# Attention, layer norm and gated low-rank FFN on 8 cores: the maxima's upper and lower parts on GpSimd, and the row maxima and read-outs reordered on VectorE

## The edit

GpSimd makes the two parts of the maxima (`pool_parts`), in the same order as its clearings. The combination of four tiles' maxima is its own function (`dve_rows`), called one block later. The reciprocals of a step's finished tiles (`dve_tile_sum`) stay at the third block of the step, and the products (`dve_tile_out`) go to the fourth. The scratch tile `masked` has two buffers.

```diff
@@ pool_program
+    pool.wait_ge(s["kinit_p"], 4)
+    for q in range(2):
+        pool_parts(pool, v, s, 0, q)
     for h in range(H):
         for t in ORDER:
+            if h + 1 < H and t == ORDER[3]:
+                pool_parts(pool, v, s, h + 1, 0)
             n = h * NS + LAST[t]
             w = v["P"][n % RING]
             pool.wait_ge(s["ex"], n + 1)
...
+        if h + 1 < H:
+            pool_parts(pool, v, s, h + 1, 1)
...
+def pool_parts(pool, v, s, h, q):
+    n = 2 * h + q
+    four = slice(4 * q, 4 * q + 4)
+    negm = v["negm"][h % 2][:, four]
+    pool.wait_ge(s["m_red"], n + 1)
+    if n >= 2:
+        pool.wait_ge(s["mr_mm"], n - 1)
+    parts = v["mt"][q].rearrange("p (r t w) -> p r t w", t=16, w=2)[:, :, 0:4]
+    whole = negm.rearrange("p t -> p () t").broadcast_to((128, 4, 4))
+    pool.tensor_copy(parts[:, :, :, 0], whole).then_inc(s["m_hi"], 1)
+    pool.wait_ge(s["m_hi"], n + 1)
+    pool.tensor_tensor(parts[:, :, :, 1], whole, parts[:, :, :, 0], op=ALU.subtract).then_inc(s["m_lo"], 1)
@@ dve_program
     for u in range(NS):
         dve_maxima(dve, v, s, 0, u)
+        if u == LAST[ORDER[3]]:
+            dve_rows(dve, v, s, 0, 0)
         if u == LAST[ORDER[3]] + 1:
             dve_turned(dve, v, s, ("m", 0, None))
     for h in range(H + 1):
         for i in range(NS if h < H else STEP):
             if h + 1 < H:
                 dve_maxima(dve, v, s, h + 1, i)
+            if i == 0 and h < H:
+                dve_rows(dve, v, s, h, 1)
+            if i == LAST[ORDER[3]] + 1 and h + 1 < H:
+                dve_rows(dve, v, s, h + 1, 0)
             for unit in WORK.get((h, i), []):
                 if unit[0] == "m":
                     dve_turned(dve, v, s, unit)
             if i % STEP == 2 and h * NS + i >= STEP:
+                for t in ENDS[i // STEP - 1]:
+                    dve_tile_sum(dve, v, s, h if i >= STEP else h - 1, t)
+            if i % STEP == 3 and h * NS + i >= STEP:
                 for t in ENDS[i // STEP - 1]:
                     dve_tile_out(dve, v, s, h if i >= STEP else h - 1, t)
@@ dve_maxima
-    if u == 0 and h >= 1:
-        dve.wait_ge(s["m_red"], 2 * h)
+    if u == 0 and h >= 2:
+        dve.wait_ge(s["m_red"], 2 * h - 2)
...
-    if u in (LAST[ORDER[3]], LAST[ORDER[7]]):
-        ...
-        dve.wait_ge(s["mx"], n + 1)
-        dve.reduce_max(negm[:, four], ...).then_inc(s["m_red"], 1)
-        dve.wait_ge(s["m_red"], n2 + 1)
-        ...
-        dve.tensor_copy(parts[:, :, :, 0], whole).then_inc(s["m_hi"], 1)
-        dve.wait_ge(s["m_hi"], n2 + 1)
-        dve.tensor_tensor(parts[:, :, :, 1], whole, parts[:, :, :, 0], op=ALU.subtract).then_inc(s["m_lo"], 1)
+def dve_rows(dve, v, s, h, q):
+    pm, negm = v["pm"][h % 2], v["negm"][h % 2]
+    four = slice(4 * q, 4 * q + 4)
+    dve.wait_ge(s["mx"], h * NS + LAST[ORDER[4 * q + 3]] + 1)
+    if h >= 2:
+        dve.wait_ge(s["m_lo"], 2 * h + q - 3)
+    dve.reduce_max(negm[:, four], pm.rearrange("p (t k) -> p t k", k=8)[:, four, :], axis=AX,
+                   negate=True).then_inc(s["m_red"], 1)
@@ the read-out, split
-def dve_tile_out(dve, v, s, h, t):
+def dve_tile_sum(dve, v, s, h, t):
     pv = ...
     dve.wait_ge(s["pv"], h * NS + (LAST[t] // STEP + 1) * STEP)
     dve.reciprocal(v["rcp"][:, t:t + 1], pv[:, 128:129]).then_inc(s["fin_rcp"], 1)
+
+def dve_tile_out(dve, v, s, h, t):
+    pv = ...
     dve.wait_ge(s["fin_rcp"], h * NT + POS[t] + 1)
```

More of the change, by code:

```diff
@@ L237, in layout @@
     v["pick"] = m("pick_sb", 202 * KB + 512, 1 * KB)
-    v["masked"] = m("masked", 16 * KB, 1 * KB)
+    v["masked"] = [m(f"masked{i}", (16 + i) * KB, 1 * KB) for i in range(2)]
     v["pm"] = [m(f"pm{i}", 3 * KB + 256 * i, 256, F32) for i in range(2)]
@@ L1125, in dve_maxima @@
     n = h * NS + u
-    pm, negm = v["pm"][h % 2], v["negm"][h % 2]
+    pm = v["pm"][h % 2]
     dve.wait_ge(s["s1"], n + 1)
-    if u == 0 and h >= 1:
-        dve.wait_ge(s["m_red"], 2 * h)
+    if u == 0 and h >= 2:
+        dve.wait_ge(s["m_red"], 2 * h - 2)
     top = pm[:, t * 8 + g:t * 8 + g + 1]
     if g == t:
-        dve.tensor_tensor_reduce(v["masked"], v["p"][f"s1_{n % 2}"][:], v["amask"], 1.0, -3.0e38,
+        dve.tensor_tensor_reduce(v["masked"][POS[t] % 2], v["p"][f"s1_{n % 2}"][:], v["amask"], 1.0, -3.0e38,
                                  op0=ALU.add, op1=ALU.max, accum_out=top).then_inc(s["mx"], 1)
@@ L1135, in dve_maxima @@
         dve.reduce_max(top, v["p"][f"s1_{n % 2}"][:], axis=AX).then_inc(s["mx"], 1)
-    if u in (LAST[ORDER[3]], LAST[ORDER[7]]):
-        q = t // 4
-        n2 = 2 * h + q
-        four = slice(4 * q, 4 * q + 4)
-        dve.wait_ge(s["mx"], n + 1)
-        dve.reduce_max(negm[:, four], pm.rearrange("p (t k) -> p t k", k=8)[:, four, :], axis=AX,
-                       negate=True).then_inc(s["m_red"], 1)
-        dve.wait_ge(s["m_red"], n2 + 1)
[L1144 to L1147, removed]
-        dve.tensor_copy(parts[:, :, :, 0], whole).then_inc(s["m_hi"], 1)
-        dve.wait_ge(s["m_hi"], n2 + 1)
-        dve.tensor_tensor(parts[:, :, :, 1], whole, parts[:, :, :, 0], op=ALU.subtract).then_inc(s["m_lo"], 1)
+def dve_rows(dve, v, s, h, q):
[6 more added lines that the diff above has]
+                   negate=True).then_inc(s["m_red"], 1)
 def dve_turned(dve, v, s, unit):
@@ L1164, in dve_tile_out @@
     dve.reciprocal(v["rcp"][:, t:t + 1], pv[:, 128:129]).then_inc(s["fin_rcp"], 1)
+def dve_tile_out(dve, v, s, h, t):
+    pv = v["p"]["pv"][:, POS[t] % 2 * 256:POS[t] % 2 * 256 + 129]
     dve.wait_ge(s["fin_rcp"], h * NT + POS[t] + 1)
```

## What the kernel has to compute

```python
q = (rmsnorm(x @ wq_a.T) @ wq_b.T)              # 32 heads of 128 (64 plain, 64 with rotary position)
ckv, k_pe = split(x @ wkv_a.T, 256)             # latent of 256, shared rotary key of 64
kv = rmsnorm(ckv) @ wkv_b.T                     # per head: 64 of key, 128 of value
scores = (q_full @ k_full.T) * scale            # causal mask
attn = softmax(scores)
x = layernorm(x + (attn @ v) @ wo.T)
# FFN: router picks 16 of 64 experts of rank 8, softmax gate
x = layernorm(x + ((x @ A_w.T) * gate) @ B_w.T * 2)      # shape (2, 4096, 4096)
```

## The kernel as it stood

| what | value |
|---|---|
| median of the timed runs | 2274.15 us |
| profiled execution, its own time | 2272.74 us |
| its span, slowest core | 2271.1 us |
| spans of the 8 cores | 2268.6 to 2271.1 us |
| granted TensorE clock, mean by core | 0.975 to 0.977 |

### One profiled run, no edit

The page is one execution under the profiler, slowest core; times in us unless marked ns, Lnnn a source line. Parts: engine busy times, 40 slices in busy tenths (PEclk is TensorE's granted clock), DMA queues, the critical chain, the costliest instruction groups (busy, mean ns, idle before and its releaser), DMA issues.

```text
span 2271.1 us, 57011 instructions; the slowest of 8 cores (2268.6 to 2271.1 us)
## 1 busy us (share of the span) xinstructions
PE 2131.9 (94%) x19528; PEld 1320.1 (58%) x19528; DVE 1236.5 (54%) x2778; ACT 1074.3 (47%) x2007; POOL 229.7 (10%) x928
## 2 busy tenths in 40 slices
PE   4499999978999999999999999999999999999995
PEld 2166663425777777777777777777644444444552
DVE  0001115568888888888888888888412211114576
ACT  0111214535777777777777777777600000001453
POOL 1000004450000000000000000000001110000000
PEclk9799999988999999999999999999999999999998
DMA  9998888001000000000000000000076666556124
GB/s 156 169 168 127 129 136 139 1 3 23 12 9 10 12 9 10 9 10 12 10 9 10 9 12 9 10 12 10 11 148 140 130 130 128 116 115 117 38 112 149
DMA packets 66480, 145.72 MB, mean 64 GB/s; under 512 B 38432, under 2 KB 42912, under 8 KB 56224
## 3 DMA queue, kind: packets, MB, share of 16 engines
q0 software_dynamic: 17168, 99.76, 26.7%
q1 hardware_dynamic: 49040, 42.31, 6.3%
HBM read 216.63 MB, written 16.78 MB: 103 GB/s over the span
## 4 chain that ended last, share of the span: by engine, by line
PE 90%; DMA 3%; DVE 2%; issue 2%; another core or an unknown queue 2%; ACT 1%; POOLq 0%; POOL 0%; ACTq 0%; DVEq 0%; SPq 0%
PE psE L739 19%; PE pv L603 12%; PE s L548 12%; PE s L582 11%; PE psK L486 6%; PE psO L500 5%; PE psC L652 5%; PE wk L529 5%; PE s L564 5%; PE wk L520 3%; PE psZ L771 3%; PE psY L808 2%; DMA x<-x_r 2%; PE s L578 1%
## 5 line engine op out<-in xcount | busy, mean ns | idle before, releaser
L1135 DVE TENSOR_REDUCE pm<-s 128x1 f32<-128x512 f32 x896 | 613.4, 689 | 130.1 <-PE s L548 111.1
L941 ACT ACTIVATE P<-s 128x512 bf16<-128x512 f32 x1152 | 595.4, 604 | 86.4 <-PE s L582 83.5
L548 PE MATMUL s<-K,Q 128*128 128x512 bf16 x1152 | 439.5, 382 | 21.7 <-DVE pm L1135 6.9
L739 PE MATMUL psE<-wo,Q 128*128 128x512 bf16 x2048 | 444.2, 380 | 4.1 <-SPq L358 3.6
L603 PE MATMUL pv<-Vx,P 128*128 128x129 bf16 x4608 | 357.2, 219 | 4.5 <-POOL P L455 0.6
L739 PEld LDWEIGHTS psE<-wo,Q 128*128 128x128 bf16 x2048 | 200.4, 98 | 246.2 <-issue 6.6
L603 PEld LDWEIGHTS pv<-Vx,P 128*128 128x128 bf16 x4608 | 300.9, 97 | 72.4 <-issue 9.1
L582 PE MATMUL s<-Q,K 128*128 128x128 bf16 (+3 forms) x4608 | 340.9, 215 | 0.0
L582 PEld LDWEIGHTS s<-Q,K 128*128 128x128 bf16 x4608 | 281.4, 98 | 84.4 <-issue 51.4
L1065 DVE TENSOR_TENSOR x<-psE,xres 128x512 bf16<-128x512 f32 x64 | 44.3, 692 | 356.7 <-PE psE L739 356.7
L931 ACT CAST Vx<-wk 128x512 bf16<-128x512 f32 x256 | 153.2, 599 | 172.5 <-PE wk L529 172.1
(11 more groups left out here) (119 smaller groups left out, 1840.9 us busy)
## 6 DMA issues: line engine op xcount, KB each, us to landing
x<-x_r POOLq DMA_DIRECT2D x32, 1024.0 KB, 24.2
wo<-wo_r POOLq DMA_DIRECT2D x32, 1024.0 KB, 9.7
xres<-x_own SPq DMA_DIRECT2D x16, 1024.0 KB, 9.9
out<-x SPq DMA_DIRECT2D x32, 512.0 KB, 3.7
wqa<-wqa_r POOLq DMA_DIRECT2D x4, 2048.0 KB, 77.9
wqb<-wqb_r POOLq DMA_DIRECT2D x4, 2048.0 KB, 24.0
A<-A_r POOLq DMA_DIRECT2D x32, 128.0 KB, 10.0
B<-B_r POOLq DMA_DIRECT2D x4, 1024.0 KB, 17.9
```

The lines of the kernel that those rows point to most:

```text
L548: pe.matmul(v["p"][f"s1_{n % 2}"][:], v["Q"][:, h * 1024 + t * 128:h * 1024 + t * 128 + 128], v["K"][h % 6][:, g * 512:(g + 1) * 512], sta ...
L739: mm = pe.matmul(v["p"][f"psE{t}"][:], v["Q"][:, h * 1024 + t * 128:h * 1024 + t * 128 + 128], v["wo"][k % 3][:, j * 512:(j + 1) * 512], s ...
L941: act.activation(v["P"][n % RING], v["p"][f"s2_{n % STEP}"][:], AF.Exp, scale=SOFTMAX_SCALE).then_inc(s["ex"], 1)
L1135: dve.reduce_max(top, v["p"][f"s1_{n % 2}"][:], axis=AX).then_inc(s["mx"], 1)
```

## Timing with the edit

Run time went down by 1.8%.

The changed kernel takes 2231.01 us (median of 4 runs, 2229.82 to 2231.79) against 2273.72 us before in the same comparison: ratio 0.9816, 95% interval 0.98 to 0.9831, or 43 us less. The profiled execution has a span of 2228.9 us (before 2271.1). In some runs the cores of one die show a lower granted clock and the run takes longer; the ratios leave such runs out.

A forecast was written before the change was run, and what follows sets the result against it. The prediction took TensorE to set the pace in attention, losing a little to VectorE. From 2274 us it took off 10 us of regained gaps and added 1 us for the later first transpose: 2265 us, range 2252 to 2281.

The forecast's parts named there:

- TensorE sets the pace in attention: Attention stage, some 1110 us: TensorE works almost without a gap, losing a little to VectorE through the maxima's two PSUM banks.
- All such gaps make 21 us over the stage: Gaps before the weight loads of the maxima's score matmuls: 16.9 us in 900, about 21 in 1110, the gain's ceiling.
- Half of the ceiling, 10 us: Attention stage: gain taken as 10 us, since some gaps have another cause and regained ones can return at the next dependency.
- About 90 us of VectorE time come free: VectorE over the attention stage: some 90 us come free, but most only lengthens its waits for TensorE.
- GpSimd ends its K copies first: Start of attention: GpSimd must end four K copies before making the first parts, moving TensorE's first transpose by about 1 us.
- The strongest way to slower: GpSimd, 32 heads: parts taking some 3 us delay a diagonal block's clearing about 1 us, giving about 2306 us.

The follow-up runs named there:

- the 27 us of the place: Kernel before, with reciprocal and product still together but both one block later, behind the maximum of the step's fourth block: 2246.76 us against 2273.45, ratio 0.988.

## Afterwards

### Why the prediction was wrong

The main cause of the 43 us: in the kernel before, VectorE put a reciprocal, a 0.18 us pause and a product (1.20 us for two of them) in front of the maximum of a step's fourth block, which TensorE needs for its second maxima matmul of the next step. With the read-out alone taken apart, the product behind that maximum, the kernel took 2238.9 us, 35 us less than before. The remaining gain came with the making of the maxima's two bf16 parts on GpSimd instead of VectorE: that alone gave 10 us (the kernel also had the second scratch buffer and a looser wait, which no run took alone).

- *TensorE sets the pace in attention and loses a little to VectorE through the two banks of the maxima.* Right in kind, too small in size. The waits labelled "issue" behind the end of a maximum were waits for VectorE: 22.3 us idle before those loads in 900 us of the kernel before, 0.9 us after.
- *All such gaps make 21 us over the stage, the ceiling of the gain.* This is the first step that failed. The term was 16.9 us in 900 us, the part called "issue" before one line's loads. The same row has 22.3 us in all, the transposes' loads lost another 9.0 us, and part of each wait lies under the record of the matmul ahead and counts as busy: a step of 4.16 us had TensorE listed busy for 3.67, and 3.51 with the same 45 matmuls after the change. Measured by the lengths of the steps, the loss was 35.07 - 33.50 = 1.57 us a head, some 49 us over the 31 heads that have the next head's maxima beside them (an upper figure, some heads may lose less). From the start of the first head's first step to the start of the last step, core 1 shows 1108.5 us before and 1062.7 us after: the term measured 46 us, where the sum had 10.
- *Half of the ceiling, 10 us, since part of the gaps has another cause and a regained gap may come back at the next dependency.* This failed too. Nothing of size came back: after the change TensorE is busy over the whole of each step, and its idle time before the transposes went with the gap ahead of it, even with the parts still made on VectorE. The half was not read from the trace. Cutting one head at its steps would have shown it: steps of 4.16 and 3.65 us where the two steps later in the head with as many matmuls (45) took 3.53.
- *About 90 us of VectorE time come free, but most of it only lengthens its waits for TensorE.* Fair as a sum: 48 us less busy, and pauses for the reciprocal of 1.1 instead of 38.6 us in 900 us. It says nothing on the gain: one extra operation of 0.68 us in each head of the kernel before cost 18 us (ratio 1.008) in the second step and nothing measurable (1.0007) in the sixth. Time on VectorE had a price only where the next maximum was wanted soon.
- *GpSimd ends its K copies first, so the first transpose moves by about 1 us.* Right: TensorE waited 7.98 us there instead of 6.89. Before the change VectorE's two small operations had taken 1.85 and 3.54 us beside those copies, against some 0.18 us each later on, and ended at 506.23 and 509.88, with the third and the fourth copy (506.20 and 509.85):

```profile
504.38 1.85 DVE L1148 CAST mt<-negm 128x16 bf16<-128x16 f32 x1
506.34 3.54 DVE L1150 TENSOR_TENSOR mt<-negm,mt 128x16 bf16<-128x16 f32 x1
```

The Trainium skill, "SBUF — State Buffer", section "SBUF: two separate sides", says that the port pair that VectorE and GpSimd share is an exclusive lock: a GpSimd operation, or a VectorE operation in a two-port mode or with two SBUF inputs, holds it for its whole instruction if it starts first. The subtraction, with two SBUF inputs, agrees with that; the cast has one, and no run here shows its mode. The whole section up to the first step is 1.4 us longer on core 1, part of it at a lower granted clock (0.50 of full speed, the lower level of 1.2 GHz, against a mean of 0.68 from 510 to 532 us in the two profiled cores), which no run took apart.
- *The strongest way to slower, parts in front of the clearings on GpSimd.* It did not come. Cast and subtraction took 202 and 219 ns on GpSimd, and TensorE waited 0.6 us in 900 us for a clearing.

The timeline of the first transpose after the change (on the slowest core, another one than before):

```profile
510.43 0.27 PE L559 MATMUL wk<-idn,mt 128*128 128x128 bf16 x1 [7.98 <-POOL mt L494]
```

What stays open: how the 27 us of the place and the 8 us that came on top would share in other orders, and why the read-outs of a head's later steps cost so little. Those of the first four steps made the next step 0.17 to 0.41 us longer, in one of them together with the parts; behind those of the fifth, seventh and eighth step it was 0.00, 0.08 and 0.00 us.

### What to carry to other kernels

Where one engine sets the pace and another feeds it through two buffers, cut the trace at the period of the work and compare the lengths of steps that hold the same work on the pacing engine; the longer ones show the loss, and their sum is a better ceiling than the idle time of one line (49 against 21 us here, with 43 measured). In the feeding engine's order, put what has a late deadline (here the products, wanted a good step later) behind what has an early one (the next maximum). A dependent pair on one engine can be taken apart with independent work between, which here brought up to 8 of the 35 us.

### What the runs showed of the hardware

- A VectorE operation that waits for the one just before it started later than an independent one: the product 0.33 us after its reciprocal (1204.36 to 1204.69 before the change; 0.33 at the median of 256), a maximum 0.11 us after a reciprocal (1185.41 to 1185.52 after it):

```profile
1185.41 0.16 DVE L1191 RECIPROCAL rcp<-pv 128x1 f32<-128x1 f32 x1
1185.52 0.69 DVE L1163 CUSTOM_DVE_ANT_0 masked<-s,amask 128x512 bf16<-128x512 f32 x1
```

- Where the transpose of the parts and the weighted products stand behind a late maxima matmul, TensorE lost more than that wait: the transpose started 0.27 us after the maxima matmul before the change and 0.22 after it, the first weighted product 0.24 us after the transpose and 0.06 (medians of 63). No row names VectorE there. In the first and third step of a head other matmuls follow the late one, 0.22 us behind it both before and after, so this is no rule for every late matmul; its cause is not shown.
- GpSimd made the 128x16 cast in 202 ns and the subtraction in 219 ns, VectorE in 179 and 180 (kernel before, 700 to 1600 us).
